# Orders of their own for the first two steps of a fused mixer and expert kernel

## What was changed

`step` gets two new branches, one for a step with a mixer and no search (step 0) and one for a step with a mixer and no stream (step 1). Both make the same calls as the old order with these flags, apart from four `tables()` calls fewer each, in another order; all other steps take the old order, which moves into the last branch word for word. Step 0 now does third 0 up to `soft` before it turns to thirds 2 and 1, and issues the next image's stacks in the order 1, 0, 2. Step 1 begins with `fc1` and the convolution of third 0, spreads the other parts between the first search rounds, loads the next image early, and issues the stacks 1 and 2 before `store_slots` and the stack 0 after it. No instruction's shape, tile or engine changes.

```diff
--- before.py
+++ after.py
@@ -309,462 +309,880 @@
         if fin:
             eng.put(s, n, k_flip[n])
 
-    if stream and first:
-        gather(0)
...
-    m.conv(s, 2, 0)
-    m.conv(s, 2, 1)
...
+    if mix and not search:
+        m.conv(s, 0, 0)
+        m.conv(s, 0, 1)
+        m.conv(s, 0, 3)
+        m.conv(s, 0, 4)
+        m.conv(s, 0, 2)
+        m.conv(s, 0, 5)
+        m.u(s, 0)
+        m.z(s, par, 0, 0)
+        m.z(s, par, 0, 1)
+        m.zs(s, 0)
+        m.pre(s, 0)
+        m.clamp(s, 0)
+        tables()
+        m.soft(s, 0)
+        m.conv(s, 2, 0)
+        m.conv(s, 2, 3)
+        m.conv(s, 2, 4)
+        m.conv(s, 2, 1)
...
+        m.fc1(s, par, k1)
...
+        m.conv(s, 1, 5)
+        m.conv(s, 2, 5)
+        m.delta(s, 0)
+        m.spread_b(s, 0)
+        m.du(s, 0)
+        m.u(s, 1)
+        m.u(s, 2)
+        m.z(s, par, 1, 0)
+        m.z(s, par, 1, 1)
+        m.dbu(s, 0)
...
+        m.zs(s, 1)
+        m.pre(s, 1)
+        m.clamp(s, 1)
+        m.zs(s, 2)
+        tables()
+        m.soft(s, 1)
+        m.pre(s, 2)
+        m.clamp(s, 2)
+        m.delta(s, 1)
+        m.soft(s, 2)
+        m.delta(s, 2)
...
+        m.decay(s, 0)
...
+        f.load(nxt, other)
+        m.rstd2(s, 0)
...
+        m.yn(s, 2)
+        f.cen1(nxt, other, 0)
+        f.sq1(nxt, 0)
...
+        f.sq1(nxt, 2)
+        f.var1(nxt, 2)
+        m.g(s, 0)
+        m.g(s, 1)
+        m.g(s, 2)
+        f.rstd1(nxt, 2)
+        f.xn(nxt, other, 1)
+        m.mix_out(s, 0, last)
+        m.mix_out(s, 1, last)
+        f.xn(nxt, other, 2)
+        f.xs(nxt, other, 0)
+        f.xs(nxt, other, 1)
+        f.xs(nxt, other, 2)
+        m.xm_turned(s, par, 0)
+        f.stack(nxt, other, 1)
+        m.xm_turned(s, par, 1)
+        m.mix_out(s, 2, last)
+        m.xm_turned(s, par, 2)
+        m.xm(s, par, 0)
+        m.xm(s, par, 1)
+        m.cen3(s, 0)
+        m.cen3(s, 1)
+        m.sq3(s, 0, last)
+        m.sq3(s, 1, last)
...
+        f.stack(nxt, other, 0)
+        m.proj(s, 0)
+        m.pr(s, 0)
+        m.x2(s, par, 0)
...
+        m.tokens(s, par, 0)
+        m.tokens(s, par, 1)
+        m.x2(s, par, 2)
+        m.tokens(s, par, 2)
+        m.xt(s, 0)
+        m.xt(s, 1)
...
+        m.xt(s, 2)
+        m.stats(s, 2)
+        f.stack(nxt, other, 2)
+        m.moments(s)
+        m.rstd4(s)
+        m.store_acc(s)
+    elif mix and not stream:
+        k1 = m.bank7()
+        m.fc1(s, par, k1)
+        m.conv(s, 0, 0)
+        m.conv(s, 0, 1)
+        q.begin_search(s)
+        m.conv(s, 0, 3)
+        q.lg_scale(s)
+        m.conv(s, 0, 2)
+        f.load(nxt, other)
+        m.relu1(s, k1)
+        q.lg_shift(s)
+        tables()
+        q.lg_exp(s)
+        q.lg_norm(s)
+        m.conv(s, 0, 4)
+        m.conv(s, 0, 5)
+        m.conv(s, 1, 0)
+        m.conv(s, 2, 0)
+        ka = q.bank7()
+        q.affinity_turn(s, ka)
+        q.affinity_copy(s, ka)
+        q.count(s, 0, ka)
+        q.ahead(s, 0)
+        k2 = m.bank7()
+        m.fc2(s, k2)
+        m.sex(s, k2)
+        m.se(s, k2)
+        m.conv(s, 1, 3)
+        m.conv(s, 2, 3)
+        total(0)
+        m.u(s, 0)
+        decide(0)
+        q.affinity_rows(s)
+        m.conv(s, 2, 1)
+        m.conv(s, 2, 2)
+        q.count(s, 1, ka)
+        m.conv(s, 1, 1)
+        m.conv(s, 1, 2)
+        total(1)
+        m.z(s, par, 0, 0)
+        m.z(s, par, 0, 1)
+        q.ahead(s, 1)
+        decide(1)
+        q.count(s, 2, ka)
+        m.conv(s, 1, 4)
+        m.conv(s, 1, 5)
+        q.ahead(s, 2)
+        total(2)
+        m.zs(s, 0)
+        m.pre(s, 0)
+        decide(2)
+        q.count(s, 3, ka)
+        m.conv(s, 2, 4)
+        m.u(s, 1)
+        q.ahead(s, 3)
...
+        q.count(s, 6, ka)
+        tables()
+        m.soft(s, 0)
+        m.soft(s, 1)
+        q.ahead(s, 6)
+        m.delta(s, 0)
+        m.delta(s, 1)
+        m.soft(s, 2)
+        q.normalise(s, 0)
...
+        q.ahead(s, 14)
+        total(14)
+        decide(14)
+        q.normalise(s, 1)
+        f.rstd1(nxt, 0)
+        f.sq1(nxt, 1)
+        q.above(s)
+        kc = q.bank7()
+        q.cross(s, kc)
+        f.xn(nxt, other, 0)
+        q.normalise(s, 2)
+        q.store_rows(s, par)
+        f.var1(nxt, 1)
+        f.cen1(nxt, other, 2)
...
+        f.xs(nxt, other, 2)
+        kh = q.bank7()
+        q.hot(s, 0, kh)
+        m.xm_turned(s, par, 0)
+        q.hot_scale(s, 0, kh)
+        m.xm(s, par, 0)
+        kg = q.bank7()
+        q.slots_pe(s, 0, kg)
+        m.xm_turned(s, par, 2)
+        q.slots_sum(s, 0, kg)
+        m.xm_turned(s, par, 1)
+        m.xm(s, par, 1)
+        f.stack(nxt, other, 1)
+        m.cen3(s, 0)
+        m.cen3(s, 1)
+        kh = q.bank7()
+        q.hot(s, 1, kh)
+        m.xm(s, par, 2)
+        q.hot_scale(s, 1, kh)
+        kg = q.bank7()
+        q.slots_pe(s, 1, kg)
+        m.sq3(s, 0, last)
+        f.stack(nxt, other, 2)
+        m.cen3(s, 2)
+        m.var3(s, 0)
+        q.slots_sum(s, 1, kg)
+        kh = q.bank7()
+        q.hot(s, 2, kh)
+        m.sq3(s, 1, last)
+        m.var3(s, 1)
+        q.hot_scale(s, 2, kh)
+        kg = q.bank7()
+        q.slots_pe(s, 2, kg)
+        m.rstd3(s, 0)
+        m.proj(s, 0)
+        m.sq3(s, 2, last)
+        m.var3(s, 2)
+        q.slots_sum(s, 2, kg)
+        q.store_slots(s, kg)
+        m.pr(s, 0)
+        m.x2(s, par, 0)
...
+        m.pr(s, 1)
+        m.x2(s, par, 1)
+        m.tokens(s, par, 0)
+        m.pr(s, 2)
+        m.x2(s, par, 2)
+        ks = q.bank7()
+        q.slots_turn(s, ks)
+        km = q.bank6()
+        q.rows_mixed(s, km)
+        q.columns(s, par, ks)
+        m.xt(s, 0)
+        f.stack(nxt, other, 0)
+        m.tokens(s, par, 1)
+        m.stats(s, 0)
+        q.match(s, par, km)
+        m.xt(s, 1)
+        m.tokens(s, par, 2)
+        m.stats(s, 1)
+        m.xt(s, 2)
+        m.store_acc(s)
+        m.stats(s, 2)
+        m.moments(s)
+        m.rstd4(s)
+    else:
+        if stream and first:
+            gather(0)
+            gather(1)
+        m.conv(s, 2, 0)
+        m.conv(s, 2, 1)
...
+        put(5)
+        m.xt(s, 1)
+        m.stats(s, 1)
+        m.xt(s, 2)
+        m.store_acc(s)
+        m.stats(s, 2)
+        m.moments(s)
+        tables()
+        m.rstd4(s)
```

More of the change, by code:

```diff
@@ L310, in put @@
             eng.put(s, n, k_flip[n])
-    if stream and first:
-        gather(0)
-        gather(1)
-    m.conv(s, 2, 0)
-    m.conv(s, 2, 1)
[L317 to L417, removed]
-    m.z(s, par, 2, 1)
-    m.relu1(s, k1)
-    total(6)
-    m.pre(s, 1)
-    m.zs(s, 2)
-    m.pre(s, 2)
@@ L512, in step @@
-    q.ahead(s, 12)
-    m.decay(s, 2)
-    scatter(5)
-    rest(1)
-    m.yc(s, 1)
-    fetch(1)
-    raw(1)
-    m.dbu(s, 2)
-    before(7)
-    gather(8)
-    m.spread_c(s, 2)
-    m.sq2(s, 0)
-    m.scan(s, 2)
-    layer2(7)
-    scale_mixed(1)
-    m.hc(s, 2)
-    total(12)
-    decide(12)
-    m.var2(s, 0)
-    q.count(s, 13, ka)
-    gelu(1, 7)
-    total(13)
-    weigh(7)
-    scatter(6)
-    m.sq2(s, 1)
-    q.ahead(s, 13)
-    tables()
-    m.rstd2(s, 0)
-    blend(1)
-    summed(1)
-    m.var2(s, 1)
```

941 lines of the change are left out of this document (629 added, 312 removed).

## The program it belongs to

```python
xm = jnp.concatenate(outs, -1) * skip_scale * xh
xm = xm.reshape(B, H * W, C) * se[:, None, :]
xm = layernorm(xm, norm_w, norm_b)
...
affinity = jax.nn.softmax(logits, axis=-1).transpose(0, 2, 1)
gating, index = jax.lax.top_k(affinity, k)
x_in = jnp.take_along_axis(x[:, None, :, :], index[..., None], axis=2)
```

## Where the time went without the edit

| | us |
|---|---|
| median of 3 runs (lowest, highest) | 2641.95 (2640.18, 2649.01) |
| the profiled execution | 2649.31 |
| its span, first to last instruction | 2647.5 |
| TensorE, VectorE, ScalarE, GpSimd busy | 2014.3, 1769.3, 1598.2, 1577.0 |
| mean granted TensorE clock | 0.875 of full |

### Profiler output for the unedited kernel

How to read it: one execution, slowest core, us unless ns; L and a number is a source line. 1 busy time by engine, 2 the same in 40 slices (tenths; PEclk the granted TensorE clock), 3 DMA queues, 4 the chain that set the end, 5 groups by cost and what they waited for, 6 DMA issues and landing times.

```text
span 2647.5 us, 42478 instructions
## 1 busy us (share of the span) xinstructions
PE 2014.3 (76%) x12104; PEld 1184.6 (45%) x12104; DVE 1769.3 (67%) x4446; ACT 1598.2 (60%) x3125; POOL 1577.0 (60%) x1169
## 2 busy tenths in 40 slices
...
GB/s 107 34 74 39 93 62 85 108 92 96 96 121 95 119 94 127 80 116 107 93 100 94 114 99 120 98 124 78 116 107 93 103 96 114 79 75 86 52 66 52
DMA packets 275594, 244.94 MB, mean 93 GB/s; under 512 B 46240, under 2 KB 245264, under 8 KB 273040
## 3 DMA queue, kind: packets, MB, share of 16 engines
...
...
## 4 chain that ended last, share of the span: by engine, by line
PE 37%; DVE 22%; issue 12%; ACT 7%; DMA 5%; SPq 4%; POOL 4%; DVEq 0%; POOLq 0%; ACTq 0%
PE psum L1578 9%; PE psum L1603 7%; DVE hots L1454 5%; PE psum L1796 3%; SPq L941 3%; PE psum L1807 2%; PE psum L1647 2%; ACT XT L1232 2%; POOL acc_dram L1045 2%; PE psum L1648 2%; PE psum L1612 2%; DVE XS L1372 2%; DVE U L1381 2%; PE psum L1790 1%; POOL G L1026 1%
## 5 line engine op out<-in xcount | busy, mean ns | idle before, releaser
L1045 POOL DMA_INDIRECT acc_dram<-Y,IDA x512 | 863.0, 1685 | 479.7 <-issue 172.2
L1026 POOL DMA_INDIRECT G<-rows_dram,IDX x512 | 542.4, 1059 | 482.2 <-issue 458.3
L1454 DVE TENSOR_SCALAR_CACHE_REDUCE hots<-A,cand 96x384 f32<-96x384 f32 x720 | 401.5, 605 | 46.3 <-ACT A L1167 40.9
L1565 DVE TENSOR_TENSOR Y<-psum,GT 128x256 f32<-128x256 f32 x256 | 107.9, 421 | 239.7 <-PE psum L1807 215.5
L1578 PE MATMUL psum<-U,m_all 128*128 128x384 f32 x576 | 239.1, 544 | 30.3 <-DVE U L1386 21.9
L1578 PE MATMUL psum<-SQ,m_all 128*128 128x384 f32 x576 | 230.9, 527 | 24.1 <-DVE DU L1347 10.6
L1796 PE MATMUL psum<-XG,w1s 128*128 128x256 f32 x512 | 189.9, 456 | 56.5 <-DVE hots L1520 27.4
L1219 ACT ACTIVATE PH<-psum,b1s 128x288 f32<-128x288 f32 x256 | 127.0, 496 | 154.4 <-PE psum L1797 154.4
L1603 PE MATMUL psum<-stack,wconv 96*32 96x384 f32 x1536 | 195.4, 635 | 13.7 <-DMA stack<-XS 13.7
L1790 PE MATMUL psum<-m_all,G 128*128 128x128 f32 x512 | 116.2, 311 | 97.4 <-DMA G<-rows_dram,IDX 54.6
L1807 PE MATMUL psum<-w2s,PH 128*128 128x128 f32 x1024 | 182.5, 308 | 0.0
...
...
## 6 DMA issues: line engine op xcount, KB each, us to landing
stack<-XS SPq DMA_DIRECT2D x384, 100.0 KB
...
```

The lines of the kernel that those rows point to most:

```text
L1026: nc.gpsimd.indirect_dma_start(G[e % NG][:, c, :], None, rows_dram[of], bass.IndirectOffsetOnAxis(IDX[of][:, col:col + 1], 0)).then_inc(ga ...
L1045: nc.gpsimd.indirect_dma_start(acc_dram, bass.IndirectOffsetOnAxis(IDA[of][:, col:col + 1], 0), Y[e % NY][:, c, :], None, compute_op=ALU.a ...
L1454: last = v.tensor_scalar((GT1, EQ1, P1)[i], A[:], cand[:, i + 1:i + 2].bitcast(F32), 0.0, ALU.is_ge, ALU.add, accum_out=cnt[:, i:i + 1])
```

## Forecast, written ahead of the run

No single engine bounds the kernel: step 0 is a chain of waiting engines, step 1's body keeps VectorE busy. Gains 3.7 + 7.1 + 8.1 + 11.8 = 30.7, less 1.7 for low-clock restarts, give 29; 2642 - 29 = 2613 us, range 2603 to 2627.

## On the chip

Run time went down by 1.2%.

Five runs of the changed kernel have a median of 2622.17 us (2596.30 to 2629.85), five of the kernel before beside them 2645.94 (2640.18 to 2660.32): ratio 0.9884, 95% interval 0.9848 to 0.992. (The ratio is an estimate over all runs; the quotient of the two medians is 0.9910.) The forecast was 2613, faster, in a range of 2603 to 2627.

The account below looks back on a forecast made before the run.

Parts of the forecast that it names:

- First convolution, second batch: Step 0's start: third 0 convolved at about 58, the rest from 73, convolutions ending at 83.4; gain 3.7 us.
- The chain of step 0: Step 0 after its convolutions: reordered thirds bring the last `yn` to 119.5 and `rstd4`'s end to 165.9; gain 7.1 us.
- The table switches: ScalarE in step 0: two more function table changes, 1.28 us per load, hidden by waits; cover of the second 0.4 us.
- The head of step 1: From `rstd4` of step 0 to the first `count`: 4.8 us instead of 12.9, stacks being there; gain 8.1 us.
- The body of step 1: Step 1 from first `count` to `rstd4`: 127.6 to 115.8 us, convolutions at high clock between search rounds; gain 11.8 us.
- the low clock: Rival in step 1: the `affinity_turn` wait drops TensorE's clock, costing 11.5 us; gain 19, time 2623, chance 0.18.
- the forecast's own case: Whole kernel: steps 0 and 1 gain 29 us, median 2613, case reaching from 2606 to 2620; chance 0.55.
- signs of being wrong: Clock of 0.50 between 165 and 185, a longer step 2, or VectorE waits above 15 us in step 1's body.
- VectorE alone: Rival in step 1: search rounds' waits all filled, body towards 105.6 us; gain 40, time 2602, chance 0.06.
- The experts' start: Rival in step 2: gathers bind it, so only their 23.7 us lead counts; time 2618, chance 0.08.
- Stacks out of order: Rival in step 0: stack 0 lands only with the others, delaying third 0; gain 22, time 2620, chance 0.06.
- Slower: Rival in step 1: 24 stack issues ahead of `store_slots` delay slots and gathers if `xs` is over 5.5 us late; 0.03.

Follow-up runs that it names:

- e2: Changed kernel with step 0 put back in its old order, step 1 new; median 2642.0 us, ratio 0.9983 to the kernel before.
- e4: Changed kernel, but step 0 convolves third 2 first and does third 0's `u` to `soft` after all convolutions; median 2632.2 us, ratio 0.9937 to the kernel before.
- e5: Changed kernel with third 0's `soft` to `dbu` moved behind the last Silu, one table switch instead of three; median 2619.6 us, ratio 0.9897 to the kernel before.
- e3: Changed kernel with step 0's second and third `xs` moved later, so the next image's stacks issue some 13 us later; median 2629.4 us, ratio 0.9931.
- e6: Changed kernel plus five unread products in step 1 where TensorE rested; median 2619.8 us, ratio 0.9885 to the kernel before.
- a1_again: Changed kernel run again, nothing edited; median 2620.8 us, ratio 0.9895 to the kernel before.
- a2_beside: Changed kernel, unedited, run on the same chip beside a version with unread products filling steps 0 and 1; median 2621.0 us, ratio 0.9881 to the kernel before.
- e7: Changed kernel with step 1's last 12 stack copies (stack 0) also issued ahead of `store_slots`; median 2631.6 us, ratio 0.9926 to the kernel before.
- e1: Changed kernel with step 1 put back in its old order, step 0 new; median 2635.6 us, ratio 0.9945 to the kernel before.

## Afterwards

### Why the prediction was right, and where it was off

**First convolution, second batch.** Predicted 58 and 73, measured 58.4 and 74.8. The end of the convolutions was to be 83.4 and is 85.0, so this term is 2.1 instead of 3.7: the last stack landed 1.6 later than before, where the prediction let it land "as before". SyncE began 0.6 later in this profile (49.20 against 48.59), and one pair of its issues took 2.27 us instead of 1.23. Before and after:

```profile
65.19 1.23 SPq L941 DMA_DIRECT2D DU<-XS  x2
65.76 2.27 SPq L1359 DMA_DIRECT2D DU<-XS  x2
```

The second is no accident of one execution. All eleven profiles that work on third 0 meanwhile have one such pair, of 2.2 to 2.9 us; the three in which the engines rest meanwhile (before, e2, e4) have none. Why the issue takes longer there is not shown.

**The chain of step 0.** The last `yn` was to start at 119.5 and starts at 121.6; `rstd4` was to end at 165.9 and ends at 166.2. The 7.1 became 8.4, so step 0 gained 10.5 for 10.8. That the end fits within 0.3 is partly luck: the walk was 2.1 too short up to `yn` and 1.8 too long behind it. Of the 10.5, 8.0 are there at the last `yn` (129.59 to 121.61), and 2.5 come behind it (46.9 us from `yn` to `rstd4` before, 44.4 now), where the prediction had 10.1 and 0.7. e4 keeps the 2.5 (44.4 there too) and loses 9.7 at `yn`: this order lives on doing third 0 while the other stacks are issued, so that its `u` to `soft` leave the chain. How much the early third 0 would be worth in the old order no run shows.

**The table switches.** Costed at nothing, with a cover of 0.4 us. The profile bears this out: after the loads that end at 69.00, 73.42 and 92.72 ScalarE still waited, 1.40 us, 11.04 us and 0.40 us, so none of them stands in the chain. With two switches taken out and third 0's `soft` to `dbu` moved back with them (e5), step 0 ended 2.7 to 4.4 later. The Trainium skill (ScalarE: Activation LUTs, What ACT_TABLE_LOAD costs) has 2.66 us for each switch; here the load shows as 1.28, and no gain from having two fewer shows.

**The head of step 1.** Predicted 8.1: the first `count` 4.8 after `rstd4` instead of 12.9. Measured 4.4 after, so 8.4. e3 shows the cause: with the stacks late and all else new, the wait is there again (10.3 us), the first `count` comes 12 us later and step 1 is 9 to 10 us longer.

**The body of step 1: the term that failed.** The 11.8 (127.6 to 115.8) measured 7.0 (120.6). The prediction let "the convolutions run at the high clock, two parts fit into a round", and gave the low clock a rival of its own, with the right place (the wait for `affinity_turn`) and a chance of 0.18. That wait came: TensorE rested 1.52 and 0.58 us around it, the clock fell to 0.50, VectorE waited 2.92 us for the second round's product where 0.29 had been a round's wait, and after a rest of 1.15 us the tail ran at 0.50 too. e6 fills the rests and changes nothing else: the body is then 114.5 us (170.27 to 284.74), the slots are stored at 268.7 (predicted 269) and the first gather comes at 278.7 (predicted 278.6). So the walk was right for the clock that it assumed, and the clock was the mistake.

Other profiles of step 1's new order show the same without any added product. They are set out by the time from the first `count` to the slots' store, from there to the end of `rstd4`, and the clock in the 4 us windows of the first rounds and of the tail:

| profile | `count` to store | store to `rstd4` | clock, rounds | clock, tail |
|---|---|---|---|---|
| e6, filled | 98.4 | 16.0 | 1.00 | 1.00 |
| e2 | 98.5 | 16.0 | 1.00 | 1.00 |
| e3 | 101.4 | 16.1 | 0.50 | 1.00 |
| e4 | 101.4 | 16.1 | 0.50 | 1.00 |
| a1_again | 101.7 | 17.6 | 0.51 | 0.66, then up |
| e5 | 101.7 | 17.7 | 0.50 | 0.57, then up |
| changed | 101.5 | 19.2 | 0.50 | 0.57, 0.50 |
| a2_beside | 101.4 | 19.2 | 0.50 | 0.50 |

Two of these windows, of e2 in the rounds and of e4 in the tail:

```profile
196.00:200.00 4.00, 3.99 (x49) 1.30 (x41) 3.61 (x20) 2.68 (x4) 0.00 (x0) 1.00 0.98 347
292.00:296.00 4.00, 4.00 (x48) 2.97 (x51) 3.86 (x15) 1.78 (x2) 3.09 (x4) 1.00 0.71 183
```

So the low clock cost 3 us in the rounds and, where it fell, 1.6 to 3.1 in the tail. The rests alone do not decide it: e2 rested 1.81 and 0.57 us at the same place in the rounds, and in all these profiles but e6 TensorE rested 1.15 to 1.36 us in the tail. The rival's own price, 11.5, was too high: the clock came back by 180, before all the convolutions were done.

**The sum.** 2.1 + 8.4 + 8.4 + 7.0 = 25.9, against 30.7, or 29 with the 1.7 taken off for restarts. The median was 9 us above the forecast: 3 of it are this; 4 are the base, a median of three runs at 2641.95 where the five beside the changed kernel had 2645.94; the other 2 are within the spread.

**The range.** 2622 lies above the forecast's own case, 2606 to 2620; it is in the range only because that took in the low clock at 2623. That it fell so close to 2623 is luck, since the low clock cost 5 to 6 us and not 11.5. Of the signs of being wrong, two came: a clock of 0.50 between 165 and 185, and 18.7 us of idle time of VectorE in step 1's body, where 15 was the mark. Step 2 was not longer.

**The other rivals.** *VectorE alone* did not come: the body keeps 18.7 us of VectorE's idle time, and with the products filled in still 12.7 (114.4 less 101.75 busy), where that case left 4.4. *The experts' start* did not decide: the gathers start 20.2 earlier, GpSimd still waits 4.33 us for ScalarE, step 2 is no longer. *Stacks out of order* did not come: third 0's convolution starts at 58.41, 16.4 us before the last stack is there. *Slower*: the mechanism is real, e7 shows it. Twelve issues more ahead of the slots put the first gather 4 to 6 us later, and the median lies 10 us higher, though the intervals overlap; in the changed kernel 4.3 of the 5.5 us of margin were left.

**What the prediction did not see** is how the two orders lean on each other. In step 1 they share a gain: step 0's order alone makes step 1 11 us shorter even in its old order (e1), step 1's alone 9 (e2, in a profile whose clock stayed up, which the table above puts at 5 to 6 us), both together 15.4 to 16.7. And step 1's order may earn again in step 2: in e1's one profile, its slowest run, step 2 began with a late stack and the low clock. There 6 us were lost against the changed kernel at `rstd4` of step 1 and 9 more in step 2; the medians lie 14 apart.
